# PSUM halves of the gate and up projections alternated by column chunk instead of by token tile

## The chip, the cores and the metric

One Trainium2 chip, all 8 cores. Each core runs the same program on its own share of the data, 4 of the 32 sequences, with no exchange between cores. The metric is the device time of the slowest core in microseconds (us).

## The reference

One transformer block with a parallel attention and MLP, on x of shape 32 x 2048 x 1024:

```python
xn = layernorm(x)
out = x + attention(xn, WQ, WK, WV, WO) + ffn(xn, w_gate, w_up, w_down)

# attention: 16 heads of 64, causal softmax
# ffn: every operand of a linear layer is quantised to FP4 and back,
#      in blocks of 16 along the last dimension
def fp4_linear(x, w):
    return einsum('bsk,nk->bsn', fp4_quant_dequant(x), fp4_quant_dequant(w))
h   = silu(fp4_linear(xn, w_gate)) * fp4_linear(xn, w_up)   # 2816 wide
ffn = fp4_linear(h, w_down)
```

fp4_quant_dequant takes the largest magnitude of each block of 16, divides by a sixth of it, rounds to the grid 0, 0.5, 1, 1.5, 2, 3, 4, 6 and multiplies back.

## The kernel before

The host splits x over the cores; each core has 4 batches (sequences) of 2048 tokens. First the weights are transposed, quantised and put into DRAM as bf16 (lines 289 to 369). Then, batch by batch (line 371): layer norm, quantisation and V projection by tiles of 128 tokens; Q and K projections; attention head by head; normalisation and output projection, whose result goes to DRAM (`attn_scr`); a barrier (line 710); and the MLP loop (lines 730 to 829), the only part that the change touches.

The order of work is written out by hand. `P.emit(engine, fn, waits, inc)` appends an instruction to the list of one engine, with the semaphore values that it waits for; each engine executes its list in order.

The MLP loop runs over t = 0 to 16, 16 tiles of 128 tokens and one more turn to finish the last. Per turn:

- SyncE loads x and the attention result of the tile (L735, L740).
- For each of 6 column chunks `ici` of the 2816 hidden columns (5 of 512, the last of 256): TensorE computes the gate projection, 8 accumulating matmuls (L755), into columns 0 to 511 of a PSUM tensor, and the up projection, 8 matmuls (L763), into its columns 512 to 1023. ScalarE takes Silu of the gate half (L769). VectorE multiplies it by the up half (L775). Then `quant` (L276) quantises the chunk: on VectorE a block maximum (L238), two small operations (L241, L244), a product (L247) and two scalar operations (L250, L253); on GpSimd an addition and a subtraction (L257, L259) on the whole chunk; on VectorE the product that writes bf16 (L269). All the chunks use the same scratch, and each step waits for the one before.
- TensorE computes the down projection of the tile before, 44 matmuls into `ps_c` (L789). VectorE adds the attention result (L798), GpSimd adds x (L803), SyncE stores (L808).
- TensorE transposes the quantised tile in 22 blocks (L818), in sets of 8, 8 and 6 into one PSUM tensor `ps_t`, and ScalarE copies each set out (L823) before the next is written. The first set waits for the last chunk's L269.

There are two PSUM tensors for gate and up, `ps_a` and `ps_b`, each with room for one chunk of both. `silu_ac` and `hmul_ve` hold the semaphore values at which the Silu and the product last read each of them. Before the change an even tile uses `ps_a` for all 6 chunks and an odd tile `ps_b`.

Of the kernel before, what the change touches and what calls it, by code (L numbers as in the profile page):

```python
# [57 lines left out]
def build_core_program(nc, S=2048, NB=4, QC=None):  # L58
# [31 lines left out]
    with es:  # L90
# [104 lines left out]
        ps_a = es.enter_context(nc.psum_tensor("ps_a", [128, 1024], F32))  # L195
        ps_b = es.enter_context(nc.psum_tensor("ps_b", [128, 1024], F32))
# [4 lines left out]
        s_w = Sem(es, nc, "s_w")  # L201
# [6 lines left out]
        s_ve = Sem(es, nc, "s_ve")  # L208
        s_ac = Sem(es, nc, "s_ac")
# [5 lines left out]
        def barrier(engines=("sync", "vector", "scalar", "tensor", "gpsimd")):  # L215
# [9 lines left out]
            waits=[(s_po, 2)], inc=(s_po, 1))  # L225
# [3 lines left out]
            waits=[(s_po, 2)], inc=(s_po, 1))  # L229
# [63 lines left out]
        for win, wout in ((wqt_in, wq_d), (wkt_in, wk_d), (wvt_in, wv_d), (wot_in, wo_d)):  # L293
            for c in range(NCD):
# [5 lines left out]
                    waits=[(s_w, s_w.n), (s_ve, stg_rd[wp])], inc=(s_w, 16))  # L300
                P.emit("vector", lambda e, stg=stg, stgb=stgb: e.tensor_copy(stgb, stg),
                       waits=[(s_w, s_w.n), (s_ws, s_ws.n)], inc=(s_ve, 1))
# [3 lines left out]
                    waits=[(s_ve, s_ve.n)], inc=(s_ws, 16))  # L306
# [3 lines left out]
        for win, wout in ((wg_in, wg_d), (wu_in, wu_d)):  # L310
            for ic in range(NI):
# [10 lines left out]
                for c in range(NCD):  # L322
# [12 lines left out]
                    waits=[(s_ac, s_ac.n)], inc=(s_ws, 16))  # L335
# [35 lines left out]
        for b in range(NB):  # L371
# [358 lines left out]
            for t in range(NT + 1):  # L730
                pp = t % 2
                if t < NT:
                    row0 = b * S + t * 128
                    xt, at = vf(F_XT[pp], D), vf(F_AT[pp], D)
                    P.emit("sync", lambda e, xt=xt, row0=row0: e.dma_start(  # L735
                        out=xt, in_=x_in[row0:row0 + 128, :]),
                        waits=[(s_x, s_x.n)] + ([(s_st, st_xt[pp])] if st_xt[pp] else []),
                        inc=(s_x, 16))
                    x_ld = s_x.n
                    P.emit("sync", lambda e, at=at, row0=row0: e.dma_start(  # L740
                        out=at, in_=attn_scr[row0:row0 + 128, :]),
                        waits=[(s_sc, s_sc.n)]
                              + ([(s_ws, ws_attn)] if t == 0 else
                                 ([(s_po, po_f_slot[pp])] if po_f_slot[pp] else [])),
                        inc=(s_sc, 16))
                    at_ld = s_sc.n
                    psg = ps_a if pp == 0 else ps_b
                    for ici in range(NICH):
                        i0 = ici * ICH
                        ilen = min(ICH, I - i0)  # L750
                        gw = ([(s_w, w_gu_ld), (s_ac, silu_ac[pp]), (s_ve, hmul_ve[pp])]
                              if ici == 0 else [(s_ac, silu_ac[pp])])
                        for c in range(NCD):
                            P.emit("tensor", lambda e, t=t, c=c, i0=i0, ilen=ilen, psg=psg,
                                   xnqt=xnqt, wgq=wgq: e.matmul(  # L755
                                psg[:, 0:ilen], xnqt[:, c, t * 128:(t + 1) * 128],
                                wgq[:, c, i0:i0 + ilen], start=(c == 0), stop=(c == NCD - 1)),
                                waits=(gw if c == 0 else []),
                                inc=((s_pe, 1) if c == NCD - 1 else None))
                        pe_g = s_pe.n  # L760
                        for c in range(NCD):
                            P.emit("tensor", lambda e, t=t, c=c, i0=i0, ilen=ilen, psg=psg,
                                   xnqt=xnqt, wuq=wuq: e.matmul(  # L763
                                psg[:, 512:512 + ilen], xnqt[:, c, t * 128:(t + 1) * 128],
                                wuq[:, c, i0:i0 + ilen], start=(c == 0), stop=(c == NCD - 1)),
                                waits=([(s_ve, hmul_ve[pp])] if (c == 0 and ici > 0) else []),
                                inc=((s_pe, 1) if c == NCD - 1 else None))
                        pe_u = s_pe.n
                        P.emit("scalar", lambda e, i0=i0, ilen=ilen, psg=psg, hbuf=hbuf: e.activation(  # L769
                            hbuf[:, i0:i0 + ilen], psg[:, 0:ilen], AF.Silu),  # L770
                            waits=[(s_pe, pe_u)] + ([(s_ve, hbuf_rd[ici])] if hbuf_rd[ici] else []),
                            inc=(s_ac, 1))
                        ac_si = s_ac.n
                        silu_ac[pp] = ac_si
                        P.emit("vector", lambda e, i0=i0, ilen=ilen, psg=psg, hbuf=hbuf: e.tensor_tensor(  # L775
                            hbuf[:, i0:i0 + ilen], hbuf[:, i0:i0 + ilen],
                            psg[:, 512:512 + ilen], op=ALU.mult),
                            waits=[(s_ac, ac_si), (s_pe, pe_u), (s_ve, s_ve.n)], inc=(s_ve, 1))
                        hmul_ve[pp] = s_ve.n
                        ve_q = quant(hbuf[:, i0:i0 + ilen], hq[:, i0:i0 + ilen],  # L780
                                     F_U, F_M, F_QS, ilen, extra_ve_wait=tr_pe_done)
                        hbuf_rd[ici] = ve_q
                    ve_hq = s_ve.n
# [104 lines left out]
```

How the kernel before makes its waits and increments, by code:

```python
        def run(e, fn=fn, ws=ws, k_inc=k_inc):  # L37
            for h, v in ws:
                e.wait_ge(h, v)
            inst = fn(e)
            if k_inc is not None:
                inst.then_inc(*k_inc)
# [8 lines left out]
        def run(e, ws=ws):  # L51
            for h, v in ws:
                e.wait_ge(h, v)
```

## Time and profile before

| | us |
|---|---|
| median of 2 runs | 10048.98 |
| the 2 runs | 9915.52 and 10182.44 |
| the profiled execution | 9911.87 |
| span of its slowest core (core 0) | 9910.3 |
| spans of the 8 cores | 9869.6 to 9910.3 |

The profile is of one execution, on the slowest of its cores. Busy time is that in which an engine executes; matmuls are pipelined and their ends are modelled. In rows of the timeline "xN" means N instructions merged into one row, and the brackets give the idle time of the engine just before the row and what ended it. `heap` is the one large SBUF tensor in which the kernel lays out all its buffers, so most operands are called heap.

### The profile page before, as it was taken

The numbers are of one execution on the slowest core, as the hardware profiler recorded it, in microseconds if no ns is written. First come the engines' busy times: TensorE is split into PE (matmuls) and PEld (weight loads), VectorE is DVE, ScalarE is ACT, GpSimd is POOL, SyncE is SP. The second block draws the span as 40 slices with busy tenths as digits, with TensorE's granted clock in tenths as the row PEclk, the third lists the DMA queues.
The fourth block names the chain that finished last, engine by engine and source line by source line (L and its number), as shares of the span: only waits on it lengthen the run. The fifth ranks groups of instructions, "written<-read, shape, count | busy, mean of one in ns | idle before, by whom it ended". The sixth has DMA issues, their size and how long they took to land.

```text
span 9910.3 us, 80974 instructions; the slowest of 8 cores (9869.6 to 9910.3 us)
## 1 busy us (share of the span) xinstructions
PE 5805.2 (59%) x21136; PEld 2187.4 (22%) x21136; DVE 2927.2 (30%) x5204; ACT 2408.6 (24%) x4112; POOL 2264.2 (23%) x2257
## 2 busy tenths in 40 slices
PE   0000014887466646885666548884666458865666
PEld 0000002322122213221222213221222222212222
DVE  1222335001144452000344460001444440002444
ACT  0000013454111123552111133551111234531111
POOL 0222222111222321112223230111232211121232
PEclk9999996655788868555888867557888775558888
DMA  3111110000400010003100100004000100022000
GB/s 113 41 41 39 48 59 22 9 1 17 139 32 26 32 47 17 1 1 105 64 32 26 49 26 9 1 1 155 26 26 32 47 24 1 1 67 96 32 26 30
DMA packets 143215, 387.42 MB, mean 39 GB/s; under 512 B 78208, under 2 KB 79232, under 8 KB 134016
## 3 DMA queue, kind: packets, MB, share of 16 engines
q1 hardware_dynamic: 142784, 382.25, 11.7%
q8 instruction: 200, 3.28, 0.1%
q14 instruction: 231, 1.89, 0.1%
HBM read 288.36 MB, written 93.32 MB: 39 GB/s over the span
## 4 chain that ended last, share of the span: by engine, by line
PE 36%; DVE 21%; POOL 16%; DMA 8%; issue 8%; ACT 7%; DVEq 1%; SPq 1%; POOLq 1%; ACTq 0%
PE ps_c L604 8%; PE ps_c L789 6%; POOL heap L257 6%; POOL heap L259 6%; PE ps_a L578 5%; POOL heap L597 4%; DVE heap L247 4%; PE ps_b L578 3%; DVE heap L238 3%; DVE heap L269 3%; PE ps_a L544 2%; DVE heap L775 2%; PE ps_b L544 2%; PE ps_a L691 2%; DVE heap L250 2%
## 5 line engine op out<-in xcount | busy, mean ns | idle before, releaser
L257 POOL TENSOR_TENSOR heap<-heap 128x512 f32<-128x512 f32 (+3 forms) x564 | 780.9, 1385 | 4651.0 <-DVE heap L253 4651.0
L604 PE MATMUL ps_c<-heap 128*65 128x512 bf16 (+3 forms) x2560 | 1175.6, 559 | 296.9 <-ACT heap L590 225.8
L597 POOL TENSOR_TENSOR heap<-heap,tri 128x128 bf16<-128x128 bf16 x1024 | 437.1, 427 | 2508.4 <-ACT heap L590 2398.7
L615 DVE CAST heap<-ps_c 64x512 bf16<-64x512 f32 x256 | 174.9, 683 | 2772.6 <-PE ps_c L604 2772.6
L269 DVE TENSOR_TENSOR heap<-heap 128x512 bf16<-128x512 f32 (+3 forms) x564 | 415.7, 737 | 1606.6 <-POOL heap L259 1585.6
L590 ACT ACTIVATE heap<-ps_a 128x512 bf16<-128x512 f32 (+1 forms) x1280 | 668.7, 574 | 602.8 <-PE ps_a L578 596.2
L259 POOL TENSOR_TENSOR heap<-heap 128x512 f32<-128x512 f32 (+3 forms) x564 | 764.5, 1356 | 82.3 <-POOL heap L257 2.2
L789 PE MATMUL ps_c<-heap 128*128 128x512 bf16 x2816 | 729.7, 426 | 5.1 <-ACT heap L823 5.1
L578 PE MATMUL ps_a<-heap 64*128 64x512 bf16 (+1 forms) x1280 | 631.2, 595 | 0.0
L323 PE MATMUL ps_t<-idn,heap 128*128 128x128 bf16 x352 | 44.5, 306 | 982.2 <-DVE heap L269 982.2
L763 PE MATMUL ps_a<-heap 128*128 128x512 bf16 (+1 forms) x1536 | 417.2, 427 | 331.7 <-DVE heap L775 331.7
L763 PE MATMUL ps_b<-heap 128*128 128x512 bf16 (+1 forms) x1536 | 416.5, 426 | 332.2 <-DVE heap L775 332.2
L604 PEld LDWEIGHTS ps_c<-heap 128*65 128x65 bf16 x2560 | 326.8, 131 | 1256.8 <-issue 1249.8
L238 DVE TENSOR_REDUCE heap<-heap 128x32 f32<-128x512 f32 (+3 forms) x564 | 412.7, 732 | 542.0 <-DMA heap<-w_up 174.1
L590 ACT ACTIVATE heap<-ps_b 128x512 bf16<-128x512 f32 (+2 forms) x1280 | 565.6, 506 | 0.1
L578 PE MATMUL ps_b<-heap 64*128 64x512 bf16 (+2 forms) x1280 | 539.6, 523 | 3.1 <-ACT heap L551 3.1
L691 PE MATMUL ps_a<-heap 128*128 128x512 bf16 x1024 | 250.0, 401 | 461.6 <-DMA heap<-wo_d 294.5
L755 PE MATMUL ps_a<-heap 128*128 128x512 bf16 (+1 forms) x1536 | 387.3, 401 | 168.1 <-ACT heap L769 148.0
L247 DVE TENSOR_TENSOR heap<-heap 128x512 f32<-128x512 f32 (+3 forms) x564 | 458.8, 813 | 60.6 <-DVE heap L244 2.3
L755 PE MATMUL ps_b<-heap 128*128 128x512 bf16 (+1 forms) x1536 | 384.7, 399 | 143.7 <-ACT heap L769 143.7
L500 PE MATMUL ps_b<-heap 128*128 128x512 bf16 x1024 | 360.0, 528 | 87.3 <-ACT heap L492 87.3
L789 PEld LDWEIGHTS ps_c<-heap 128*128 128x128 bf16 x2816 | 306.6, 109 | 413.7 <-issue 151.3
(73 smaller groups left out, 5307.4 us busy)
## 6 DMA issues: line engine op xcount, KB each, us to landing
heap<-x SPq DMA_DIRECT2D x128, 512.0 KB, 3.6
heap<-rz_d SPq DMA_DIRECT2D x64, 512.0 KB, 6.6
attn_scr<-heap SPq DMA_DIRECT2D x64, 512.0 KB, 2.6
heap<-attn_scr SPq DMA_DIRECT2D x64, 512.0 KB, 4.4
out<-heap SPq DMA_DIRECT2D x64, 512.0 KB, 2.6
heap<-wg_d SPq DMA_DIRECT2D x4, 5632.0 KB, 19.8
heap<-wu_d SPq DMA_DIRECT2D x4, 5632.0 KB, 33.3
heap<-wd_d SPq DMA_DIRECT2D x4, 5632.0 KB, 18.1
```

The lines of the kernel that those rows point to most:

```text
L238: P.emit("vector", lambda e: e.tensor_reduce(m_, src3, axis=AX.X, op=ALU.max, apply_absolute_value=True), waits=[(s_ve, s_ve.n)], inc=(s_v ...
L247: P.emit("vector", lambda e: e.tensor_tensor(u.rearrange("p (b w) -> p b w", w=16), src3, rb, op=ALU.mult), waits=[(s_ve, s_ve.n)], inc=(s ...
L257: P.emit("gpsimd", lambda e: e.tensor_tensor(u, u, M, op=ALU.add), waits=[(s_ve, ve_m), (s_po, s_po.n)], inc=(s_po, 1))
L259: P.emit("gpsimd", lambda e: e.tensor_tensor(u, u, M, op=ALU.subtract), waits=[(s_po, s_po.n)], inc=(s_po, 1))
L269: P.emit("vector", lambda e: e.tensor_tensor(out_bf.rearrange("p (b w) -> p b w", w=16), u.rearrange("p (b w) -> p b w", w=16), scb, op=AL ...
L578: n=n, kt_sb=kt_sb, qt_sb=qt_sb: e.matmul(ps[:, 0:n], kt_sb[s_ * 64:(s_ + 1) * 64, p_, j * 128:(j + 1) * 128], qt_sb[s_ * 64:(s_ + 1) * 64 ...
L590: P.emit("scalar", lambda e, eb=eb, ps=ps, n=n: e.activation(eb[:, 0:n], ps[:, 0:n], AF.Exp, scale=0.125), waits=[(s_pe, sc_pe[j])], inc=( ...
L597: P.emit("gpsimd", lambda e, eb=eb: e.tensor_tensor(eb[:, 0:128], eb[:, 0:128], tri[:], op=ALU.mult), waits=[(s_ac, ac_exp), (s_po, s_po.n ...
L604: p_=p_, s_=s_, vst=vst, jm=jmax: e.matmul(pv[0:65, off:off + n], vst[:, j, p_ * 2 + s_, 0:65], eb[:, 0:n], start=(j == 0), stop=(j == jm ...
L755: xnqt=xnqt, wgq=wgq: e.matmul(psg[:, 0:ilen], xnqt[:, c, t * 128:(t + 1) * 128], wgq[:, c, i0:i0 + ilen], start=(c == 0), stop=(c == NCD ...
L763: xnqt=xnqt, wuq=wuq: e.matmul(psg[:, 512:512 + ilen], xnqt[:, c, t * 128:(t + 1) * 128], wuq[:, c, i0:i0 + ilen], start=(c == 0), stop=(c ...
L789: wdq=wdq: e.matmul(ps_c[:, ca:cb], hqt[:, it * 128:(it + 1) * 128], wdq[:, it, ca:cb], start=(it == 0), stop=(it == NI - 1)),
```

## The change

The PSUM tensor is chosen by the parity of the chunk (`ip = ici % 2`) instead of that of the tile (`pp = t % 2`). The semaphore values of the last Silu and of the last product are kept by the same parity. A gate group waits for the Silu that last read its tensor, an up group for the product that last read it: within a tile these are now those of two chunks before, where they were those of the chunk before. The wait for the gate and up weights stands at the first chunk of tile 0 alone. Nothing is added to or taken from the computation.

```diff
-                    psg = ps_a if pp == 0 else ps_b
                     for ici in range(NICH):
+                        ip = ici % 2
+                        psg = ps_a if ip == 0 else ps_b
                         i0 = ici * ICH
                         ilen = min(ICH, I - i0)
-                        gw = ([(s_w, w_gu_ld), (s_ac, silu_ac[pp]), (s_ve, hmul_ve[pp])]
-                              if ici == 0 else [(s_ac, silu_ac[pp])])
+                        gw = [(s_ac, silu_ac[ip])] + ([(s_w, w_gu_ld)] if (t == 0 and ici == 0) else [])
...
-                                waits=([(s_ve, hmul_ve[pp])] if (c == 0 and ici > 0) else []),
+                                waits=([(s_ve, hmul_ve[ip])] if c == 0 else []),
...
-                        silu_ac[pp] = ac_si
+                        silu_ac[ip] = ac_si
...
-                        hmul_ve[pp] = s_ve.n
+                        hmul_ve[ip] = s_ve.n
```

## Rows read from the trace of the kernel before

**Rows 1.** The page: engines' busy time; granted clock of TensorE in 40 equal slices.
```profile
PE 5805.2 (59%) x21136; PEld 2187.4 (22%) x21136; DVE 2927.2 (30%) x5204; ACT 2408.6 (24%) x4112; POOL 2264.2 (23%) x2257
...
PEclk9999996655788868555888867557888775558888
```

**Rows 2.** Table of windows: the MLP loop of the first batch.
```profile
core 0: us, PE busy (x) PEld busy (x) DVE busy (x) ACT busy (x) POOL busy (x), PEclk, DMA share, GB/s
2624.00:3520.00 896.00, 593.96 (x2585) 251.43 (x2583) 394.80 (x784) 100.51 (x145) 262.95 (x208) 0.87 0.09 34
```

**Rows 3.** Timeline (start, duration, instruction, [idle before <-releaser]), VectorE, tile 7, chunks 3 and 4.
```profile
3037.49 0.69 DVE L775 TENSOR_TENSOR heap<-heap,ps_b 128x512 f32<-128x512 f32 x1
...
3044.63 0.69 DVE L269 TENSOR_TENSOR heap<-heap 128x512 bf16<-128x512 f32 x1 [3.05 <-POOL heap L259]
3045.43 0.69 DVE L775 TENSOR_TENSOR heap<-heap,ps_b 128x512 f32<-128x512 f32 x1
```

**Rows 4.** Timeline of TensorE, the same tile, up of chunk 2, gate of chunk 3.
```profile
3030.40 2.30 PE L763 MATMUL ps_b<-heap 128*128 128x512 bf16 x8 [3.26 <-DVE heap L775]
3033.59 3.57 PE L755 MATMUL ps_b<-heap 128*128 128x512 bf16 x8 [0.89 <-ACT heap L769]
```

**Rows 5.** Timelines of TensorE and VectorE, boundary of tiles 7 and 8.
```profile
3047.92 11.79 PE L789 MATMUL ps_c<-heap 128*128 128x512 bf16 x44
3059.55 0.61 PE L818 MATMUL ps_t<-idn,heap 128*128 128x128 bf16 x8
...
3063.26 0.49 PE L818 MATMUL ps_t<-idn,heap 128*128 128x128 bf16 x6 [1.25 <-ACT heap L823]
3063.60 1.89 PE L755 MATMUL ps_a<-heap 128*128 128x512 bf16 x8
3065.32 1.89 PE L763 MATMUL ps_a<-heap 128*128 128x512 bf16 x8
...
3058.24 0.43 DVE L269 TENSOR_TENSOR heap<-heap 128x256 bf16<-128x256 f32 x1 [1.97 <-POOL heap L259]
...
3068.20 0.69 DVE L775 TENSOR_TENSOR heap<-heap,ps_a 128x512 f32<-128x512 f32 x1 [6.67 <-ACT heap L769]
```

**Rows 6.** The same, boundary of tiles 0 and 1.
```profile
2673.76 1.01 PE L818 MATMUL ps_t<-idn,heap 128*128 128x128 bf16 x8 [10.65 <-DVE heap L269]
...
2678.28 0.80 PE L818 MATMUL ps_t<-idn,heap 128*128 128x128 bf16 x6 [1.25 <-ACT heap L823]
2678.87 3.62 PE L755 MATMUL ps_b<-heap 128*128 128x512 bf16 x8
2682.28 2.54 PE L763 MATMUL ps_b<-heap 128*128 128x512 bf16 x8
...
2673.08 0.42 DVE L269 TENSOR_TENSOR heap<-heap 128x256 bf16<-128x256 f32 x1 [1.90 <-POOL heap L259]
```

**Rows 7.** The same, boundary of tiles 8 and 9.
```profile
3113.42 0.61 PE L818 MATMUL ps_t<-idn,heap 128*128 128x128 bf16 x8 [0.85 <-DVE heap L269]
...
3117.13 0.80 PE L818 MATMUL ps_t<-idn,heap 128*128 128x128 bf16 x6 [1.25 <-ACT heap L823]
3117.72 3.26 PE L755 MATMUL ps_b<-heap 128*128 128x512 bf16 x8
...
3112.74 0.43 DVE L269 TENSOR_TENSOR heap<-heap 128x256 bf16<-128x256 f32 x1 [1.97 <-PE ps_c L789]
...
3123.70 0.69 DVE L775 TENSOR_TENSOR heap<-heap,ps_b 128x512 f32<-128x512 f32 x1 [9.21 <-ACT heap L769]
```

**Rows 8.** Timeline of VectorE: first product of tiles 1, 7 and 15.
```profile
2685.81 0.69 DVE L775 TENSOR_TENSOR heap<-heap,ps_b 128x512 f32<-128x512 f32 x1 [12.30 <-ACT heap L769]
...
3013.71 0.69 DVE L775 TENSOR_TENSOR heap<-heap,ps_b 128x512 f32<-128x512 f32 x1 [7.02 <-ACT heap L769]
...
3450.52 0.69 DVE L775 TENSOR_TENSOR heap<-heap,ps_b 128x512 f32<-128x512 f32 x1 [7.02 <-ACT heap L769]
```

**Rows 9.** Table of windows: gate and up groups, boundary of tiles 0 and 1.
```profile
2679.00:2684.00 5.00, 5.00 (x14) 1.70 (x13) 0.00 (x0) 0.80 (x1) 0.00 (x0) 0.54 0.00 0
```

## Prediction

> **What bounds the kernel now.** I read the page first: the engine totals say that no engine is full, TensorE least idle at 59% [rows 1], and the line of the granted clock says that TensorE runs between half and full speed [rows 1]. So shares decide nothing; the stage that the diff touches does. That is the gated-MLP loop (lines 730 to 829), which runs once per batch, four times, and takes some 896 us each time: the table of windows gives the busy times of all engines for the first [rows 2]. 4 x 896 = 3584 of 9910 us can be touched at all; all four are the same program, so one stands for all.
>
> Inside one tile the timeline of VectorE shows a closed chain [rows 3]. The product of L775 starts at 3037.49, the quantisation runs on VectorE and GpSimd until L269, which starts at 3044.63, and the next product follows at 3045.43, 0.11 us after L269 ends. Chunk to chunk this is 7.94 us, and VectorE's only long idle in it (3.05 us before L269) is a wait for GpSimd, not for a matmul. TensorE in the same stretch shows holes: it waits 3.26 us for the product before its up group at 3030.40, 0.89 us for Silu before the gate group at 3033.59 [rows 4]. Those are the holes that the diff closes, but they are slack: a gate group and an up group take 1.89 us each at full clock and 3.57 us at half [rows 4, 5], and 7.14 us still fits in 7.94. **Inside the tile the bound is the VectorE/GpSimd chain, which no edit touches.**
>
> TensorE sets the time only at the boundary between tiles. VectorE's last L269 of tile 7 starts at 3058.24 (ends 3058.67); the transposes start at 3059.55, when the down projection has ended; then come transposes and ScalarE copies in turn, the gate group (3063.60), the up group (3065.32), and the next tile's first product at 3068.20 [rows 5]. From L269 to that product: 9.96 us, nearly all of it TensorE and ScalarE in series. A whole tile, from 3013.71 to 3068.20, is 54.49 us; the mean of tiles 1 to 14 of the first batch is (3450.52 - 2685.81)/14 = 54.62 us [rows 8].
>
> **The change, part by part.**
>
> *PSUM halves alternate by chunk.* A gate group now waits for the Silu of two chunks before, an up group for the product of two chunks before. Both are a whole chain step (7.94 us) earlier than what they waited for. TensorE so runs ahead, but the product of each chunk still stands on VectorE behind L269 of the chunk before. Gain per chunk: 0. The cover is the GpSimd wait in the chain; if the chain were gone, the Silu hole (0.89) and the product hole (up to 3.26) would be the gain.
>
> *The down projection moves.* The last up group waited for the product of chunk 4 (starts 3045.43, ends 3046.12) and now waits for that of chunk 3 (ends 3038.18). The half-clock gate and up groups fit between. The down projection began 1.80 us after its product (3047.92), so it begins at about 39.98, and with its present 11.79 us it ends at 51.77 instead of 59.7 [rows 3, 5]. The transposes behind it cannot move with it: they need L269 of the last chunk, which ends at 3058.67. At a boundary where only that is waited for, they start 0.26 us after it (2673.50 to 2673.76) [rows 6]. So 0.88 us of waiting becomes 0.26: a gain of 0.62 here, and of nothing in tile 8, where the transposes had already waited 0.85 us for L269 [rows 7]. And a new hole opens in front of the transposes: from 51.77 to 58.93, **7.2 us in which TensorE has nothing at all**. With a down projection at full clock throughout (1.89 us per 8 matmuls, 10.4 us for 44) the hole is 8.5 us; at half clock throughout (3.57 us per 8, 19.6 us) there is none.
>
> *What the hole costs.* This is the term that decides. Three places of the trace tell what idleness in front of work does. After 3.26 us without work the clock falls within the up group that follows (2.30 us instead of 1.89), and the gate group of 3033.59 takes 3.57 us instead of 1.89: half clock [rows 4]. In tile 8, after 0.85 us of idleness and two sets of transposes, the clock falls in the middle: the third set takes 0.80 instead of 0.49 and the gate group 3.26 us, and L269 to product is 3123.70 - 3112.74 = 10.96 us [rows 7]. And the boundary between tiles 0 and 1 is a full model of the new one: tile 0 has no down projection, TensorE stands 10.65 us, and all that follows runs slow: transposes 1.01 us for the first set and 0.80 for the last instead of 0.61 and 0.49; gate 3.62 and up 2.54 us instead of 1.89 each [rows 6]. The table of windows gives a granted clock of 0.54 for these two groups [rows 9]. L269 to product: 2685.81 - 2673.08 = 12.73 us. The hole of 7.2 us lies between the 3.26 and the 10.65 us, both of which were followed by half clock, so I take the 12.73.
>
> The Trainium skill (TensorE: Matmul & The Clock Gate, section "HAM oscillation — how this bites in real kernels") describes the same thing: bursts separated by waits begin each time at the gated clock. This trace agrees at the boundary of tile 0 with its 12.73 us. By the rule the sum is the one below; without it, it would be the gain of the first rival.
>
> *Sum.* Boundary: 12.73 - 9.96 = 2.77 us above tile 7. The mean tile is already 0.13 us above tile 7 (54.62 against 54.49), so 2.64 us each. Tile 0 to 1 of each batch already has the slow boundary, so 14 per batch change: 56 x 2.64 = +148 us. At the end of each batch the last transposes take 5.32 (2673.76 to 2679.08) instead of 4.20 us (3059.55 to 3063.75) and the last down projection starts colder: about 2 us each, an estimate, +8 us. **+156 us** on the profiled execution's 9911.87 us: **10068 us, +1.6%**.
>
> *What costs nothing.* The wait for the weights (w_gu_ld) moves to tile 0 alone; at later tiles it was met long before. L798, which waits for the down projection, and GpSimd's addition behind it come no later than now; VectorE has 6.67 us idle after L798 [rows 5], so neither is late. SyncE's loads and stores keep their order; their waits are met earlier.
>
> The two runs of before are 9915.52 and 10182.44 us; the profiled execution is like the lower, and their median lies 133 us above it. My sum is against the lower one, and the range leaves room for a median that mixes likewise.
>
> **The rivals.**
>
> *A: the clock stays up over the hole.* Then only the shorter wait counts: between 0 and 0.62 us x 56 = 35 us of gain; half of it, as boundaries like tile 8 gain nothing: 9894 us. For it: the hole is shorter than tile 0's, and the transposes of tile 7, right behind dense matmuls, ran at full clock. Against: the fall after 3.26 us [rows 4], and in tile 8 after 0.85 us and transposes [rows 7]. This is the case on the other side; it decides if the transposes' three sets start at 0.61 us.
>
> *B: half clock through the whole first gate and up group.* 2 x 3.57 = 7.14 us instead of the 5.95 (2678.87 to 2684.82) of rows 6: 1.19 us x 56 = +67 more, 10135 us, 2.3% slower. For it: the moment at which the clock returns is not set by the program. Against: at the one boundary behind a long hole the up group took 2.54 us, so the clock was back within it [rows 6].
>
> *C: only some boundaries fall*, because the down projection itself runs partly or wholly at half clock after the new, longer holes between chunks and so fills the hole (10.4 to 19.6 us, above). With half the boundaries: 9912 + 78 = 9990 us. Against: today 11.79 us, of which only the beginning is slow, since the dense group brings the clock back.
>
> Is there a case in which VectorE is freed inside the tile and the kernel gains 2% (198 us, 3.5 us a tile)? It would need the product to wait for matmuls, and it starts 0.11 us after L269 [rows 3]. I see none.
>
> **How the numbers follow.** About 2% is what a measurement of this kernel can tell from no change. My forecast 0.72, A 0.08, B 0.10, C 0.10. Faster by over 2%: 0.02 (A reaches 0.4% at most; the rest is what I overlook). Slower by over 2%: B and the upper tail of the forecast, 0.13. Within 2%: 0.85. The range: A is left out (0.08), C is taken in with some 0.5% of scatter below it, 9940; above, B's 10135 and part of the 133 us of a mixed median: 10210. The likeliest case alone runs from 10030 to 10110.
>
> **What would show it.** Right: within a chunk still 7.94 us between products; the down projection beginning some 8 us earlier; then 7 to 8 us of idle TensorE ended by L269; transposes of 1.01 us per 8 in nearly every tile; the tile at 57.3 us; the four MLP stages some 39 us longer each; all other stages as before. Wrong: transposes at 0.61 us behind the hole (A); up groups of 3.57 us in front of the first product (B); down projections above 15 us (C); a chunk step other than 7.94 us would overturn the reading of the chain itself.

## The result: 1.25% slower, and where the profile shows it

| | before | after |
|---|---|---|
| median of all runs, us | 10020.11 (10 runs) | 10102.53 (11 runs) |
| the profiled execution, us | 9911.87 | 10065.88 |
| ratio, undisturbed runs | | 1.0125, 95% interval 1.0076 to 1.0174 |

The change makes the kernel slower, by less than 2% but clearly by more than nothing. The profiled executions lie 154.0 us apart. In some executions the cores of one die are granted a lower clock (0.81 in stretches where it is otherwise 1.0) and take longer: ratios leave out the clearly longer ones, and where such stretches lie on core 0 in a profile used below (down projection held to chunk 4's product, half the down projection, 16 fillers late), the mean tile without them is 56.23, 57.12 and 54.65 us.

The page of the kernel after (slowest core; engine totals, TensorE's granted clock in 40 slices) shows hardly more than that the clock is lower where [rows 1] had eights in the MLP loop:

```profile
span 10064.3 us, 80914 instructions; the slowest of 8 cores (10023.8 to 10064.3 us)
...
PE 5838.4 (58%) x21136; PEld 2281.7 (23%) x21136; DVE 2927.1 (29%) x5204; ACT 2408.4 (24%) x4112; POOL 2263.7 (22%) x2257
...
PEclk9999987655777767556788767557877675558787
```

The same number of matmuls, the same work on VectorE, ScalarE and GpSimd. The table of windows has the first MLP loop (columns as in [rows 2]); its window is 934 us where 896 us sufficed, VectorE and GpSimd are busy for 394.8 and 262.8 us, as before to 0.2 us, and the granted clock fell from 0.87 to 0.79:

```profile
2631.00:3565.00 934.00, 603.63 (x2586) 275.39 (x2583) 394.76 (x784) 100.56 (x145) 262.83 (x208) 0.79 0.09 33
```

Within a tile nothing moved. The timeline of VectorE (start, duration, instruction) has chunk 3's and chunk 4's products of tile 7 7.93 us apart, as in [rows 3]; further down, the last L269 and the next tile's first product, 11.51 us apart where [rows 5] had 9.96:

```profile
3061.05 0.69 DVE L775 TENSOR_TENSOR heap<-heap,ps_b 128x512 f32<-128x512 f32 x1
...
3068.98 0.69 DVE L775 TENSOR_TENSOR heap<-heap,ps_a 128x512 f32<-128x512 f32 x1
...
3081.78 0.42 DVE L269 TENSOR_TENSOR heap<-heap 128x256 bf16<-128x256 f32 x1 [1.97 <-POOL heap L259]
...
3093.29 0.69 DVE L775 TENSOR_TENSOR heap<-heap,ps_a 128x512 f32<-128x512 f32 x1 [9.69 <-ACT heap L769]
```

TensorE's timeline of the same boundary, to be laid beside [rows 5]:

```profile
3062.98 11.12 PE L789 MATMUL ps_c<-heap 128*128 128x512 bf16 x44
3082.47 1.01 PE L818 MATMUL ps_t<-idn,heap 128*128 128x128 bf16 x8 [8.37 <-DVE heap L269]
...
3086.99 0.80 PE L818 MATMUL ps_t<-idn,heap 128*128 128x128 bf16 x6 [1.25 <-ACT heap L823]
3087.58 3.00 PE L755 MATMUL ps_a<-heap 128*128 128x512 bf16 x8
3090.41 1.89 PE L763 MATMUL ps_a<-heap 128*128 128x512 bf16 x8
```

The down projection begins 1.2 us after chunk 3's product ends, where it used to begin 1.80 us after chunk 4's. It ends early, TensorE then has nothing to do for 8.37 us, and what follows runs slow: transposes of 1.01 us for a set of 8 (0.61 before), a gate group of 3.00 us (1.89 before). The windows over these transposes and over the groups behind them give a granted clock of 0.50, the lower of the two levels (1.2 of 2.4 GHz), and of 0.76:

```profile
3082.40:3087.50 5.10, 2.53 (x22) 2.09 (x23) 1.20 (x1) 2.03 (x2) 2.34 (x1) 0.50 0.09 33
3087.60:3092.20 4.60, 4.60 (x19) 1.90 (x18) 0.00 (x0) 0.80 (x1) 0.00 (x0) 0.76 0.65 238
```

This is so in the whole kernel. The table of groups by line has all 1408 transposes in one row (count, busy us, mean ns of one, idle us before them). Before:

```profile
L818 PE MATMUL ps_t<-idn,heap 128*128 128x128 bf16 x1408 | 116.4, 227 | 210.1 <-ACT heap L823 159.9 <-DVE heap L269 50.1
```

After:

```profile
L818 PE MATMUL ps_t<-idn,heap 128*128 128x128 bf16 x1408 | 180.5, 305 | 734.9 <-DVE heap L269 574.9 <-ACT heap L823 160.0
```

The idle time ended by L269 went from 50.1 to 574.9 us, and the transposes behind it from 227 to 305 ns each. (On top of that comes what the first gate and up groups lose.)

The first products of tiles 1 and 15 give the mean tile: (3494.53 - 2692.74)/14 = 57.27 us, against 54.62 [rows 8].

```profile
2692.74 0.69 DVE L775 TENSOR_TENSOR heap<-heap,ps_a 128x512 f32<-128x512 f32 x1 [12.26 <-ACT heap L769]
...
3494.53 0.69 DVE L775 TENSOR_TENSOR heap<-heap,ps_a 128x512 f32<-128x512 f32 x1 [11.25 <-ACT heap L769]
```

That is 2.65 us a tile in the first batch. Over all four batches the mean tile of core 0 went from 54.65 to 57.24 us, and 56 x 2.59 = 145 us of the 154 are these boundaries. Another 2.3 us lie in the four stretches from tile 15's first product to the next batch's first product, or to the end. And 7.0 us lie before the first product of the first MLP loop (at 2635.95 us where it was at 2628.97), in code that the change does not touch: among the cores of the kernel before alone, that moment lies anywhere from 2599.1 to 2629.4 us.

### The profile page after: what moved, and what is told of

Read it like the earlier page. It is cut to its first block, busy times and chain, and to the rows that moved or that the text cites. A ratio compares the mean times of both kernels' runs of the same rounds, so it can differ in the third digit from the quotient of the medians.

```text
span 10064.3 us, 80914 instructions; the slowest of 8 cores (10023.8 to 10064.3 us)
## 1 busy us (share of the span) xinstructions
PE 5838.4 (58%) x21136; PEld 2281.7 (23%) x21136; DVE 2927.1 (29%) x5204; ACT 2408.4 (24%) x4112; POOL 2263.7 (22%) x2257
## 3 DMA queue, kind: packets, MB, share of 16 engines
q14 instruction: 231, 1.89, 0.1%
## 4 chain that ended last, share of the span: by engine, by line
PE 31%; DVE 24%; POOL 18%; issue 9%; DMA 8%; ACT 7%; DVEq 1%; SPq 1%; POOLq 1%; ACTq 0%
PE ps_c L604 8%; POOL heap L257 7%; POOL heap L259 7%; PE ps_a L578 5%; POOL heap L597 4%; DVE heap L247 4%; DVE heap L238 4%; DVE heap L269 4%; PE ps_b L578 3%; DVE heap L775 2%; DVE heap L253 2%; DVE heap L250 2%; PE ps_a L544 2%; PE ps_b L544 2%; PE ps_a L691 2%
## 5 line engine op out<-in xcount | busy, mean ns | idle before, releaser
L269 DVE TENSOR_TENSOR heap<-heap 128x512 bf16<-128x512 f32 (+3 forms) x564 | 415.7, 737 | 1606.4 <-POOL heap L259 1606.4
L789 PE MATMUL ps_c<-heap 128*128 128x512 bf16 x2816 | 704.8, 415 | 5.0 <-ACT heap L823 5.0
L763 PE MATMUL ps_a<-heap 128*128 128x512 bf16 x1536 | 498.3, 482 | 277.3 <-DVE heap L775 277.3
L323 PE MATMUL ps_t<-idn,heap 128*128 128x128 bf16 x352 | 44.5, 306 | 983.3 <-DVE heap L269 983.3
L818 PE MATMUL ps_t<-idn,heap 128*128 128x128 bf16 x1408 | 180.5, 305 | 734.9 <-DVE heap L269 574.9
L238 DVE TENSOR_REDUCE heap<-heap 128x32 f32<-128x512 f32 (+3 forms) x564 | 412.7, 732 | 543.5 <-DMA heap<-w_up 174.7
L775 DVE TENSOR_TENSOR heap<-heap,ps_a 128x512 f32<-128x512 f32 x192 | 132.1, 688 | 1369.1 <-ACT heap L769 1355.8
L691 PE MATMUL ps_a<-heap 128*128 128x512 bf16 x1024 | 253.5, 405 | 462.8 <-DMA heap<-wo_d 290.7
L823 ACT COPY heap<-ps_t 128x1024 bf16<-128x1024 bf16 (+1 forms) x192 | 181.0, 943 | 1402.2 <-PE ps_t L818 1402.2
L763 PE MATMUL ps_b<-heap 128*128 128x512 bf16 (+1 forms) x1536 | 345.1, 376 | 273.6 <-DVE heap L775 273.6
L755 PE MATMUL ps_a<-heap 128*128 128x512 bf16 x1536 | 464.1, 456 | 19.5 <-DMA attn_scr<-heap 19.5
```

Source lines behind the costliest of these rows:

```text
L238: P.emit("vector", lambda e: e.tensor_reduce(m_, src3, axis=AX.X, op=ALU.max, apply_absolute_value=True), waits=[(s_ve, s_ve.n)], inc=(s_v ...
L269: P.emit("vector", lambda e: e.tensor_tensor(out_bf.rearrange("p (b w) -> p b w", w=16), u.rearrange("p (b w) -> p b w", w=16), scb, op=AL ...
L755: xnqt=xnqt, wgq=wgq: e.matmul(psg[:, 0:ilen], xnqt[:, c, t * 128:(t + 1) * 128], wgq[:, c, i0:i0 + ilen], start=(c == 0), stop=(c == NCD ...
L763: xnqt=xnqt, wuq=wuq: e.matmul(psg[:, 512:512 + ilen], xnqt[:, c, t * 128:(t + 1) * 128], wuq[:, c, i0:i0 + ilen], start=(c == 0), stop=(c ...
L789: wdq=wdq: e.matmul(ps_c[:, ca:cb], hqt[:, it * 128:(it + 1) * 128], wdq[:, it, ca:cb], start=(it == 0), stop=(it == NI - 1)),
```

## The experiments

The theory: alternating the PSUM halves costs nothing and gains nothing in itself; by letting the down projection start one chunk earlier it opens a hole in front of the transposes, the clock falls in it, and transposes, gate and up groups pay. Its rivals: the alternation costs by itself (its waits, two engines on the PSUM tensors); the boundary is slow for another reason; what counts is how much TensorE does in a tile, not where.

"Held" below means that the down projection waits for one more thing before it starts; "fillers" are matmuls whose result nobody uses.

All runs in one table. "Tile" and "slow boundaries" are of core 0, over the 56 boundaries between tiles 1 and 15 of the four batches: the mean from one tile's first product to the next tile's, and how many boundaries took over 10 us from the end of the last L269 to the first product. "Hole" is the mean idleness of TensorE just in front of the transposes. Ratios are to the kernel before, with 95% intervals.

| kernel | tile, us | hole, us | slow boundaries | ratio |
|---|---|---|---|---|
| before | 54.65 | 0.1 | 8 of 56 | 1 |
| after | 57.24 | 8.3 | 56 | 1.0125 (1.0076 to 1.0174) |
| after, down projection held to chunk 4's product | 56.17 | 0.5 | 53 | 1.0116 (1.0053 to 1.0179) |
| after, held 3 instructions longer | 54.64 | 0.0 | 8 | 0.9980 (0.9933 to 1.0027) |
| before, half the down projection | 57.21 | 4.6 | 56 | 1.0108 (1.0059 to 1.0158) |
| after, 16 fillers early | 57.11 | 4.9 | 56 | 1.0149 (1.0107 to 1.0190) |
| after, 16 fillers late | 54.78 | 0.4 | 21 | 1.0016 (0.9973 to 1.0058) |
| after, 36 fillers | 55.95 | 0.7 | 48 | 1.0042 (0.9992 to 1.0093) |
| after, 41 fillers | 55.06 | 0.0 | 25 | 0.9987 (0.9941 to 1.0032) |

### Holding the down projection back

```diff
                         hmul_ve[ip] = s_ve.n
+                        if ici == 4:
+                            ve_hold = s_ve.n          # second run: s_ve.n + 3
...
-                                waits=([(s_ac, ac_tr_all), (s_sc2, w_d_ld)]
+                                waits=([(s_ac, ac_tr_all), (s_sc2, w_d_ld), (s_ve, ve_hold)]
```

> The changed kernel, but each down projection also waits for the product of chunk 4 of the running tile, so that it begins where it began before the change (a little earlier: some 0.1 us after that product instead of 1.8). The alternation of the PSUM halves stays. Theory (the loss is the idle TensorE in front of the transposes, by its clock): the hole shrinks from 8.4 us to 1 to 2 us, most boundaries run at full clock, the mean tile falls from 57.24 us to 54.5 to 55.3 us, the whole to 9905 to 9950 us on the scale of the profiled executions (before 9912, after 10066); some boundaries still fall, as that of tiles 8 and 9 before. Rival (the alternation itself costs, by its waits or by two engines on the PSUM tensors): the tile stays at 57.2 us and the whole at 10066 us.

Measured: tile 56.17 us, so only 1.07 of the 2.59 us came back, where I had expected most of it (54.5 to 55.3 us). The ratio, 1.0116, can't be told from that of the unheld kernel (56 x 1.52 us would be 0.9%). TensorE's timeline on core 0 at the end of tile 8 (L791 is the down projection here, L820 the transposes):

```profile
3114.08 1.87 PE L791 MATMUL ps_c<-heap 128*128 128x512 bf16 x4 [6.16 <-DVE heap L775]
3116.17 10.18 PE L791 MATMUL ps_c<-heap 128*128 128x512 bf16 x39 [0.22 <-issue]
3126.63 0.61 PE L820 MATMUL ps_t<-idn,heap 128*128 128x128 bf16 x8 [0.28 <-DVE heap L269]
...
3130.34 0.80 PE L820 MATMUL ps_t<-idn,heap 128*128 128x128 bf16 x6 [1.25 <-ACT heap L825]
3131.36 2.52 PE L755 MATMUL ps_a<-heap 128*128 128x512 bf16 x7 [0.22 <-issue]
```

A hole of 0.28 us is left at this boundary, and the clock still falls, but later: not before the transposes but during them, in the third set. (The mean hole is 0.5 us over all 56 boundaries, and 0.73 us over the 35 tiles without a stretch at 0.81; all 35 boundaries are slow.) The down projection began 1.6 us earlier than before the change, since it no longer follows an up group. Either the theory's hole was too coarse a notion, or the alternation does cost something. The next run tells which.

> As the run with the down projection held to the product of chunk 4, but held three VectorE instructions longer (to the end of that chunk's L244), 1.5 us later, which is within 0.3 us of where it began before the change. Everything else of the change stays. Theory: no hole in front of the transposes, the clock is kept as before the change, mean tile 54.5 to 54.9 us, the whole 9905 to 9925 us: the change costs nothing but by the earlier down projection. Rival (alternating the PSUM halves costs by itself, for example by the denser bursts at the head of a tile and the longer waits behind them): 56.2 us a tile as in the run held to the product.

Measured: tile 54.64 us, 8 slow boundaries, ratio 0.9980. This is the kernel before, to 0.01 us a tile, with every edit of the change in it but one: when the down projection starts. TensorE's timeline on core 0, end of tile 8, has it begin after L244, end against the transposes, and lose nothing:

```profile
3082.41 11.26 PE L791 MATMUL ps_c<-heap 128*128 128x512 bf16 x44 [7.69 <-DVE heap L244]
3093.50 0.61 PE L820 MATMUL ps_t<-idn,heap 128*128 128x128 bf16 x8
...
3097.55 1.89 PE L755 MATMUL ps_a<-heap 128*128 128x512 bf16 x8
```

It waits 7.69 us here, nearly as long as TensorE waits in the kernel after. (The 8 slow boundaries, 10.8 to 11.0 us, have no hole; 5 of them stand behind the same tiles as slow ones of the kernel before.) **The loss is shown to be the start of the down projection, and nothing else of the change; and not how long TensorE idles, but that it idles in front of the transposes.** The rival that the alternation itself costs is out.

### The same hole in the kernel before, made by taking work away

```diff
-                    for it in range(NI):          # down projection
+                    for it in range(NI // 2):
...                                  # the end of the accumulation moves with it
```

> The kernel before the change, with half of the down projection: only 11 of the 22 row blocks, 22 matmuls instead of 44 (that part of the computation is left out). It begins at the same time and ends some 5.2 us earlier, which opens a hole of about 4.5 us in front of the transposes in the kernel before, without any alternation of PSUM halves. Theory (clock): transposes of 1.01 us, mean tile 57.0 to 57.5 us instead of 54.65: removing TensorE work makes the kernel slower, 9912 + 56 x 2.6 - 4 x 5 (last down projection of each batch) = 10038 us. Rival (the alternation is needed for the loss, or TensorE's work is what counts): the wait for the down projection goes, 54.1 us a tile, 9912 - 30 - 20 = 9860 us.

Measured: tile 57.21 us, ratio 1.0108, profiled execution 10076.17 us. Half the down projection is gone, 22 matmuls a tile, and the kernel is slower by 1.1%. TensorE's timeline on core 0, end of tile 7:

```profile
3051.87 5.57 PE L789 MATMUL ps_c<-heap 128*128 128x512 bf16 x21
3062.86 1.01 PE L818 MATMUL ps_t<-idn,heap 128*128 128x128 bf16 x8 [5.41 <-DVE heap L269]
...
3067.97 3.03 PE L755 MATMUL ps_a<-heap 128*128 128x512 bf16 x8
```

The halves still alternate by tile here, so the hole alone makes the loss, of the same size.

### Filling the hole with matmuls that do nothing

```diff
+                if t < NT and prev is not None:
+                    for k in range(16):            # 16, 36 or 41
+                        P.emit("tensor", lambda e, t=t, xnqt=xnqt, wgq=wgq: e.matmul(
+                            ps_d[:, 0:512], xnqt[:, 0, t * 128:(t + 1) * 128],
+                            wgq[:, 0, 0:512], start=True, stop=True),
+                            waits=[], inc=None)    # late: first one waits for the last product
                 if t < NT:
                     done = 0                       # transposes
```

`ps_d` is a PSUM tensor added for them. Two runs have the same 16 fillers a tile, in different places.

> The changed kernel with 16 idle matmuls, as many as in the late filler, but directly behind the down projection, so that 4.9 us of idleness lie between them and the transposes. Theory (what counts is the idleness directly in front of the transposes): transposes of 1.01 us, mean tile 57.1 to 57.4 us, the whole 10055 to 10075 us, as the changed kernel. Rival (it is the amount of TensorE work in the tile that keeps the clock): the same as the late filler, 54.7 us on its undisturbed cores, 9905 to 9935 us.

> The changed kernel with 16 idle matmuls that wait for the last chunk's product, so that they lie in the last 5.3 us before the transposes and leave 3.5 us of idleness between the down projection and them. Theory (clock): they begin at half clock and the clock is back before or near their end, so the transposes and groups run mostly at full clock; mean tile 54.5 to 56 us, the whole 9900 to 10000 us. Rival (only an unbroken stream keeps the clock, so any hole of over 3 us spoils the boundary): 57.2 us a tile.

Measured: early, tile 57.11 us, all 56 boundaries slow, as without fillers. TensorE, end of tile 7 (L816 the fillers, L826 the transposes):

```profile
3065.00 3.62 PE L816 MATMUL ps_d<-heap 128*128 128x512 bf16 x15
3073.53 1.01 PE L826 MATMUL ps_t<-idn,heap 128*128 128x128 bf16 x8 [4.91 <-DVE heap L271]
```

Late, tile 54.78 us. TensorE on core 0, end of tile 7 (L818 the fillers, L828 the transposes), and the table of windows over the same stretch (columns as in [rows 2]). The first five fillers run at full clock, behind a hole of 3.56 us; then the clock falls to 0.50, and it is back for the last fillers, the transposes and the gate group (of the 16 fillers the trace has 15 records):

```profile
3062.04 3.34 PE L818 MATMUL ps_d<-heap 128*128 128x512 bf16 x10 [3.56 <-DVE heap L777]
3065.60 1.74 PE L818 MATMUL ps_d<-heap 128*128 128x512 bf16 x5 [0.22 <-issue]
3067.18 0.61 PE L828 MATMUL ps_t<-idn,heap 128*128 128x128 bf16 x8
...
3071.23 1.89 PE L757 MATMUL ps_a<-heap 128*128 128x512 bf16 x8
...
3062.10:3063.10 1.00, 1.00 (x5) 0.43 (x6) 0.75 (x3) 0.00 (x0) 0.00 (x0) 1.00 0.00 0
3063.20:3066.50 3.30, 3.08 (x9) 1.13 (x9) 1.12 (x4) 0.00 (x0) 1.45 (x2) 0.50 0.00 0
3066.70:3072.00 5.30, 2.80 (x29) 1.84 (x28) 1.30 (x2) 2.54 (x3) 2.34 (x1) 1.00 0.06 25
```

Of the 21 slow boundaries, 5 lie in a stretch at 0.81; the other 16 all have a hole of 1.37 to 1.75 us between the fillers and the transposes, and the 35 boundaries that kept the clock have at most 0.04. (Cores 4 to 7, with the lower clock named with the result, took 55.7 us a tile.) Same work, 2.3 us a tile apart: it is the place that counts, and the rival of "how much TensorE does" is out.

> The changed kernel with 36 matmuls of 512 columns into an unused PSUM tensor between the down projection and the transposes; their result is used by nothing. At full clock they take 36 x 0.216 = 7.8 us of the 8.4 us hole. Theory (clock): first set of transposes 0.61 us, gate and up groups 1.89 us each, boundary from the last L269 to the first product 9.3 to 9.7 us instead of 12.1 to 12.7, mean tile 54.1 to 54.6 us, the whole 9880 to 9915 us: adding 15 us of TensorE work a tile takes 2.7 us away. Rival (the boundary is slow for another reason, such as the ScalarE copies or semaphores): the tile stays at 57.2 us or rises.

Measured: tile 55.95 us, better than the kernel after by 1.3 us with 36 matmuls more, but not the 54.1 to 54.6 expected. (The 15 us of added work in this expectation and in that of 41 fillers is a slip: at 0.216 us each, 36 take the 7.8 us that it also names.) The run contains its own comparison. TensorE at the ends of tiles 4 and 5 (L826 the transposes, L757 the gate group):

```profile
2882.30 7.93 PE L816 MATMUL ps_d<-heap 128*128 128x512 bf16 x35
2890.07 0.61 PE L826 MATMUL ps_t<-idn,heap 128*128 128x128 bf16 x8
...
2894.11 1.89 PE L757 MATMUL ps_a<-heap 128*128 128x512 bf16 x8
...
2943.91 0.61 PE L826 MATMUL ps_t<-idn,heap 128*128 128x128 bf16 x8 [0.90 <-DVE heap L271]
...
2947.62 0.80 PE L826 MATMUL ps_t<-idn,heap 128*128 128x128 bf16 x6 [1.25 <-ACT heap L831]
2948.22 3.62 PE L757 MATMUL ps_a<-heap 128*128 128x512 bf16 x8
```

Over the 56 boundaries the split is clean: the 8 with no hole took 9.1 to 9.4 us, the 48 with a hole of 0.59 to 1.60 us took 10.2 to 11.9. The kernel before divides in the same way: its 8 slow boundaries (10.4 to 10.6 us) are the 8 with a hole, of 0.82 to 1.21 us, as that of [rows 7], and the other 48 (hole at most 0.09 us) took 8.9 to 9.8. So I formed the sharper theory that half a microsecond decides, and closed the hole.

> As the filler run of 36 matmuls, now with 41 (8.9 us at full clock), so that they reach up to or a little past the end of the last L269 and no hole is left in front of the transposes. With 36 the four tiles whose filler reached the end (4, 10, 11, 15 of the first batch) took 54.3 to 54.6 us and the others, with 0.6 to 1.6 us of hole, 55.2 to 57.1. Theory (a hole of half a us in front of the transposes is enough to lose the clock in or behind them): most boundaries at full clock, mean tile 54.4 to 55.0 us although each has 15 us more of TensorE work than the changed kernel, the whole 9890 to 9935 us on the scale of the profiled executions. Rival (the clock is lost by the work's total or by where the tile falls, not by the hole): 55.9 us a tile as with 36.

Measured: tile 55.06 us, just above what was expected, ratio 0.9987; but 25 boundaries are slow, and 24 of them have no hole (at most 0.1 us). In 7 of those the fillers themselves ran late, past L269 by 1.4 to 1.8 us. For the other 17 I have no cause. The 8 slow boundaries of the run held 3 instructions longer have no hole either. The sharper theory is thus right in one direction only: in the kernel before and in the filler runs every boundary with a hole of over half a microsecond fell; without one most hold, but not all, and some with 0.2 to 0.4 us hold too. The transposes' own waits (1.25 us for ScalarE's copy in front of the second and of the third set) are there in any case, and a fall in or behind them needs no hole. What decides between boundaries without a hole stays open.

### Using the hole

If the hole is in the wrong place because nothing is there to do, something useful may be put there. The next tile's gate and up groups need the input, not the transposes; they only stood behind them in TensorE's list.

```diff
+            def mm_chunk(t, ici):
+                ...                                  # gate and up groups and Silu, as in the loop
                     for ici in range(NICH):
+                        psg, i0, ilen, pe_u, ac_si = (pre_mm.pop((t, ici)) if (t, ici) in pre_mm
+                                                      else mm_chunk(t, ici))
...                                                  # behind the down projection:
+                ac_t0 = s_ac.n
+                if t + 1 < NT:
+                    for ici in range(2):
+                        pre_mm[(t + 1, ici)] = mm_chunk(t + 1, ici)
                 if t < NT:
                     done = 0                         # transposes; first set waits for ac_t0
```

> The changed kernel with the gate and up groups (and Silu) of the next tile's chunks 0 and 1 issued in front of the transposes instead of behind them. They need nothing of the transposes, and with the halves alternating by chunk both have a free PSUM tensor by then. They take 4 x 1.75 = 7.0 of the 8.4 us hole, and the next tile's first product is no longer behind the transposes: it can follow L269 and L798 at once. Theory: the boundary from the last L269 to the first product falls from 12 us to about 1.9 us (L269 0.43, L798 1.23, two small gaps), the tile to 46.5 us, and the whole by 60 x 10.7 us = 640 us to about 9425 us, 5% below the kernel before; the transposes may well run at half clock, which is then covered. Rival (TensorE is then too full, or the transposes' copies and GpSimd's addition become late): 48 to 52 us a tile, 9500 to 9750 us.

> The changed kernel with only chunk 0 of the next tile in front of the transposes. It fills 3.5 of the 8.4 us and leaves 4.9 us idle. Theory (the clock, now through chunk 1): transposes at half clock end 5.6 us after the last L269, chunk 1's groups take some 6 us behind them, Silu 1 us: its product comes 12.5 us after the last L269, where the chain would want it after 9.3 us (1.35 + 7.94). So the first chunk step is 3 us longer, 11 us instead of 7.94, the tile 49.2 to 50.2 us and the whole 9590 to 9650 us, no better than the same hoist on the kernel before (49.75 us a tile). Rival (the hole's clock no longer matters once the product is ahead): 46.5 to 47.2 us a tile, 9440 to 9470 us, as with two chunks.

> The kernel before, halves by tile, with the next tile's chunk 0 issued in front of the transposes (chunk 1 can't be, its PSUM tensor is taken). The down projection still ends at the last L269, so the groups (3.5 us) and Silu come behind that: the first product about 5.5 us after the last L269 ends and the tile 50.5 to 51.5 us, the whole 9912 - 60 x 3.6 = 9700 us, give or take 50. If the alternation is worth nothing even then, it is as fast as the run with two chunks hoisted on the changed kernel; if the alternation is what lets the hoisted work lie in the hole, it is 200 to 300 us slower than that.

| kernel | tile, us (core 0) | first chunk step, us | ratio |
|---|---|---|---|
| before, chunk 0 ahead | 50.10 | 8.38 | 0.9665 (0.9614 to 0.9717) |
| after, chunk 0 ahead | 48.81 | 10.19 | 0.9631 (0.9606 to 0.9656) |
| after, chunks 0 and 1 ahead | 47.30 | 8.69 | 0.9569 (0.9514 to 0.9624) |

The version with two chunks beats both kernels, by 4.3% that before; its profiled execution took 9470.05 us, where I had expected about 9425. TensorE on core 0 at the end of tile 8 (L738 and L746 are gate and up, L796 the down projection, L829 the transposes) runs without a break from the last up group to within 0.51 us of the transposes:

```profile
3008.09 11.50 PE L796 MATMUL ps_c<-heap 128*128 128x512 bf16 x44
3019.43 1.89 PE L738 MATMUL ps_a<-heap 128*128 128x512 bf16 x8
...
3024.61 1.89 PE L746 MATMUL ps_b<-heap 128*128 128x512 bf16 x8
3027.01 0.61 PE L829 MATMUL ps_t<-idn,heap 128*128 128x128 bf16 x8 [0.51 <-DVE heap L269]
```

This is one of the better boundaries: the hole in front of the transposes is 1.4 us in the mean (0.2 to 3.3), and at 41 of the 56 some of the transposes run at half clock, as I had allowed for (at 7 of the other 15 the hole is over 0.5 us). It no longer matters. On VectorE the next tile's first product (L782) follows the last L269 after 1.86 us, start to start, where it took 11.51 in the kernel after:

```profile
3026.33 0.42 DVE L269 TENSOR_TENSOR heap<-heap 128x256 bf16<-128x256 f32 x1 [1.97 <-POOL heap L259]
3026.86 1.22 DVE L805 TENSOR_TENSOR heap<-ps_c,heap 128x1024 f32<-128x1024 f32 x1
3028.19 0.69 DVE L782 TENSOR_TENSOR heap<-heap,ps_a 128x512 f32<-128x512 f32 x1
...
3029.77 0.96 DVE L241 TENSOR_SCALAR heap<-heap 128x32 f32<-128x32 f32 x1
```

I had expected 46.5 us a tile; 0.7 of the 0.8 us over it are in the first chunk step (8.69 against 7.98 before), and that last row has them (more below). The 10 us of the boundary are off the critical path, clock and all. The chain within the tile, which I had called the bound, now is the bound everywhere: 47.30 us is six chunks and one addition.

With one chunk ahead on the kernel after, the rest of the hole still costs: chunk 1's groups stand behind slow transposes, the first chunk step is 10.19 us. It costs less than the 11 us I expected, and the tile lies below the expected 49.2 to 50.2 us. TensorE at the end of tile 7:

```profile
3020.06 1.01 PE L829 MATMUL ps_t<-idn,heap 128*128 128x128 bf16 x8 [4.13 <-DVE heap L269]
...
3025.60 3.09 PE L738 MATMUL ps_b<-heap 128*128 128x512 bf16 x7 [0.22 <-issue]
```

I expected it to be no better than the same hoist on the kernel before, 49.75 by my reckoning; it is better by 1.3 us a tile (48.81 against 50.10), since there chunk 0's groups lie behind a down projection that ends with L269 (TensorE and VectorE, end of tile 7 of that run, L796 the down projection):

```profile
3014.70 10.23 PE L796 MATMUL ps_c<-heap 128*128 128x512 bf16 x44
...
3025.02 0.42 DVE L269 TENSOR_TENSOR heap<-heap 128x256 bf16<-128x256 f32 x1 [1.97 <-PE ps_c L796]
...
3029.37 0.69 DVE L782 TENSOR_TENSOR heap<-heap,ps_a 128x512 f32<-128x512 f32 x1 [2.54 <-ACT heap L753]
```

That run too did better than expected, 50.10 against 50.5 to 51.5 us a tile and 9635.63 against about 9700 us, and it lies 166 us above the version with two chunks, less than the 200 to 300 named. The ratios alone, whose intervals overlap, could not rank the two runs with one chunk; the tiles do: the eight cores lie between 48.76 and 48.82 us in the one and between 50.10 and 50.26 us in the other. **So the alternation is worth something after all: it moves the down projection out of the way, and that pays once there is work to put in its place** (one chunk: 1.3 us a tile; two, for which the kernel before has no free PSUM tensor: 2.8 us). Most of the gain of 4.3% is the hoist's, though: one chunk ahead gives the kernel before 3.3%.

## Why the prediction was right

The forecast was 10068 us for the execution and 1.6% slower; the profiled execution took 10065.88 us, the median of all runs is 10102.53 us, and the ratio 1.0125, whose interval holds 1.016. Step by step:

- *The chain is the bound within the tile, the edit gains nothing there.* Right: 7.93 us between products, as forecast to 0.01.
- *The down projection moves a chunk earlier.* Right, and further than I said: in tile 7 it began 1.2 instead of 1.8 us after its product and took 11.12 instead of 11.79 us, so the hole is 8.4 us and not 7.2. I had carried over the delay and the length of the place it moved from. It changed nothing, as both are long enough for the clock.
- *The wait for the down projection shrinks to 0.26 us.* Right in every tile (mean 0.26).
- *The hole costs what tile 0's does, 12.73 us from L269 to the first product.* This was the term that decided. Measured on core 0: 12.07 us from the end of L269, or 12.5 from its start. 0.2 us too much, as in some tiles the clock came back sooner; the shortest of the 56 took 10.98 us from the end.
- *56 boundaries, 2.64 us each.* All 56 fell, and the mean is 2.59 us. That it is so close owes something to luck: the boundary after was taken 0.2 us too long, and the boundary before as well (9.96 + 0.13 = 10.09 us, where its mean is 9.91). The 0.13 us by which the mean tile exceeds tile 7 do not lie in the boundary, so they should not have been subtracted.
- *+8 us for the last tile of each batch.* Too much: 2.3 us for the four. That the sum nevertheless meets the profiled execution to 2 us is luck, since 7.0 of the 154 us lie before the first MLP loop, where the two kernels are the same.
- *Rival A* (the clock stays up) is out: no boundary behind the hole kept it. *Rival B* (half clock through gate and up) is out: it would take 13.5 us from the end of L269 (12.30 + 1.19), and the longest of the 56 took 12.64. *Rival C* (the down projection fills the hole at half clock) is out: it took at most 11.81 us, and the hole was never under 7.1 us.

What made it work was not knowledge of the clock but a boundary in the trace before that already had the hole. What I had wrong beside these sizes stands in the experiments: I took "a hole" to mean some microseconds and expected the held down projection, with up to 1 or 2 us left, to cure most of it. It cured 1.1 of 2.6 us. Rows 7 had said so, with 0.85 us of idleness and a fall in the third set of transposes; I used them as a witness for the fall and not for its threshold.

The Trainium skill's section "HAM oscillation — how this bites in real kernels" ("TensorE: Matmul & The Clock Gate"), on which the prediction leaned beside its rows, is borne out: the loss came with the hole in two different kernels and went with it. Its example has waits of 3 to 5 us between the bursts; here 0.59 to 1.60 us in front of the transposes did it as well, at 48 of 48 boundaries. The same page (Part 4: PE-mode transpose) says that transpose-mode work "doesn't count as PE-busy the same way". The kernel after agrees: the transposes brought the clock back at none of the 56 boundaries. But behind dense matmuls they do run at the full clock, 0.61 us a set.

## What to carry to other kernels

Before giving an engine more slack, ask where the idle time will go: here TensorE's idleness just in front of critical work cost that work up to half its speed, while the same idleness elsewhere cost nothing (54.64 against 57.24 us a tile by one wait of 7.7 us put in another place). Look for a place in the trace of before that already has the new situation, such as a loop's first turn, and price the change by it. And where double buffering gains nothing by itself, see what it now allows to be moved: here the hole it opened, filled with the next tile's matmuls, made 4.3%, of which the same move without it gives 3.3% (with one chunk).

## What the runs showed of the hardware

The clock can fall behind a hole and not in it: in the windows over the late fillers it was still 1.00 when work began again behind 3.56 us of idleness, and fell to 0.50 five fillers later, in the middle of dense matmuls. And no length of the hole alone decides: 0.28 us in front of the transposes, with the transposes' own waits behind it, were followed by the fall in the held run, 0.31 and 0.39 us were not in the run of 41 fillers, and in the run held 3 instructions longer the clock fell at 8 boundaries without any hole.

VectorE's small L241 (128 x 32, f32) takes 0.18 us in every tile of the kernel before. In the version with two chunks ahead the first one of tile 9 took 0.96 us and ended at 3030.73; GpSimd's addition of the finished tile, which falls on it there, ended at 3030.70. So it is in nearly every tile: in 56 of 60 the first L241 ended within 0.04 us of the addition's end, and in 53 it took 0.96 or 0.97 us:

```profile
3028.35 2.35 POOL L810 TENSOR_TENSOR heap<-heap 128x1024 f32<-128x1024 f32 x1 [2.19 <-DVE heap L805]
```

VectorE's L238 right in front of it ran beside the same addition unhindered (0.69 us). The Trainium skill ("SBUF — State Buffer", section "SBUF: two separate sides") has VectorE and GpSimd share a pair of ports under an exclusive lock, for VectorE's two-port modes; the end times agree with it, but that L241 runs in such a mode no run shows. It costs 0.7 us a tile, and I did not try to move the addition.
